# A fused attention and gate block: the last down product moved into the attention stage, with the work around it

## The chip, the cores and the metric

The kernel runs on one core of a Trainium2 chip. The metric is the device time of one execution in microseconds (us). One profiled execution gives the rows that this text reads.

The engines are named as the profile names them: PE is TensorE, PEld its weight loads, DVE is VectorE, ACT is ScalarE, POOL is GpSimd, SP is SyncE, which only issues transfers here.

## What is computed

The inputs are 8 sequences of 512 tokens of width 128, in float32. The layer norm feeds two branches, and the output is `x + s * silu(f)`:

```
xn = layernorm(x)
s  = attention(xn; 16 heads of 8, causal, rotary) @ w_proj + b_proj
f  = (silu(xn @ wg.T) * (xn @ wu.T)) @ wd.T          # hidden 384, the "down" product
y  = x + s * silu(f)                                  # silu(f) is the "gate" of a sequence
```

## The kernel before

Each engine has its own program, and semaphores join them. A batch is one of the 8 sequences (`B = 8`, numbered 0 to 7), with 512 tokens on four tiles of 128 rows. There are two stages.

**The products stage** runs once per batch. ACT normalises, PE transposes and multiplies: gate and up products by three hidden chunks (L884, L892), the rotary halves of Q and K (L898, L900), V (L907), and then, one batch late, the down product of the batch before (`down`, L865, 12 matmuls that the trace counts as 24 records). ACT takes the gate's silu from PSUM (`outer_gate`, L545) and stores it in `gate_all`. DVE multiplies the hidden chunks (L732) and turns Q and K (`rope`, L744, L746, L751). Q and K are split into three bf16 parts by `high_parts` (ACT, L557), `rest_of` (DVE, L737), `mid_parts` (ACT, L561) and `low_parts` (POOL, L431). SP writes the parts of a batch to DRAM with nine transfers (`write_part`, L294), and later loads them back in another layout (`load_aug`, L322).

In the last batch PE also transposes the first group's shifts (L969), which POOL makes in `shift_parts` (L445 to L451) and ACT copies (L573); PE goes on only after that copy.

**The attention stage** runs in steps `step(b, g)`: batch `b`, group `g` of four heads. A step has on PE ten score tiles (`exp_tile`, L920), five tiles for the row maxima two groups ahead (`max_tile`, L939 and L943), and four pieces of values (`values`, L961, from the step before); ACT takes 10 exponentials (L629), DVE the row maxima (L718 to L723), POOL four masks (L481) and the shifts. A step's place in time is told here by its first values piece, L961. SP loads group g+3 at the start of a step, then the shift rows of group g+1 (`shift_rows`, L330), and then what is left. PE ends group 0 of a batch with the projection of the batch two before (L976); DVE adds the bias (`projected`, L801), POOL multiplies by the gate and adds x (`finish`, L498, L501).

The first eight steps, (0,0) to (1,3), also carry leftovers of the products stage: parts of batches 6 and 7, and their 18 writes (`write_last_parts`), of which `LAST_WRITES` says how many each step takes:

```
LAST_WRITES = (0, 4, 7, 10, 13, 16, 16, 18)   # step n issues writes LAST_WRITES[n] to LAST_WRITES[n+1]
```

## Time and profile before

| what | us |
|---|---|
| median of 3 runs | 338.67 (338.6 to 339.87) |
| the profiled execution | 339.77 |
| its span, first to last instruction | 337.8 |
| PE, DVE, ACT, POOL busy | 308.7, 268.9, 243.8, 165.2 |
| mean granted TensorE clock | 0.983 of full |

The span is 1.97 us shorter than the time of the same execution. The profiled execution is 1.10 us above the median. PE is the busiest engine with 91% of the span. The busy share of an engine is a mean over two unlike stages, so what a step is worth is read from its own stretch.

### The profile page before, as it was taken

To read this page: it belongs to the slowest core of one execution; us is meant where nothing else is said; L and a number is where in the kernel's file an instruction comes from. 1 tells how busy PE (TensorE), PEld (TensorE's weight loads), DVE (VectorE), ACT (ScalarE), POOL (GpSimd) and SP (SyncE) were. 2 spreads that over 40 slices of the span, in tenths; PEclk is the share of its full clock that TensorE was granted. 3 is DMA by queue.
4 is the path that set the end of the run, shared out by engine and by line. 5 is a ranking of instruction groups with operands and counts; after the bars stand their busy time and mean duration, and the time that the engine had idled before them with its cause. 6 is when DMAs were issued, how large, how long until landed. Compare 5 with 4: busy or idle time off the path is not lost.

```text
span 337.8 us, 10795 instructions
## 1 busy us (share of the span) xinstructions
PE 308.7 (91%) x3445; PEld 159.5 (47%) x3445; DVE 268.9 (80%) x375; ACT 243.8 (72%) x472; POOL 165.2 (49%) x333
## 2 busy tenths in 40 slices
PE   0799999999999889799999999999999999999872
PEld 0455775465564524334454454454454454454231
DVE  3797567598685779798999999999999999997013
ACT  1548656365543879688988988988988998998930
POOL 5000330320332465645477488478577577567560
PEclk9999999999999769999999999999999999999999
DMA  7900078676343464465344344234334334432102
GB/s 214 254 0 0 20 188 191 165 186 175 91 111 78 113 174 111 120 171 155 92 146 118 99 135 138 83 130 130 94 123 131 102 112 131 112 114 81 58 0 63
DMA packets 40001, 39.77 MB, mean 118 GB/s; under 512 B 7926, under 2 KB 29862, under 8 KB 39974
## 3 DMA queue, kind: packets, MB, share of 16 engines
q1 hardware_dynamic: 39222, 38.54, 41.8%
q10 hardware_dynamic: 752, 0.89, 1.0%
q8 instruction: 15, 0.25, 0.3%
q14 instruction: 12, 0.10, 0.1%
HBM read 20.43 MB, written 18.58 MB: 115 GB/s over the span
## 4 chain that ended last, share of the span: by engine, by line
PE 68%; DVE 8%; SPq 8%; issue 6%; DMA 4%; ACT 4%; POOL 1%; DVEq 0%; POOLq 0%; ACTq 0%
PE o_ps L961 16%; PE bank L920 9%; PE m_ps L943 9%; PE bank L865 6%; PE m_ps L939 5%; PE m_ps L892 4%; PE m_ps L884 4%; SPq L322 3%; PE bank L907 2%; PE m_ps L900 2%; PE o_ps L892 2%; PE m_ps L898 2%; DMA KA<-scratch 2%; DVE rmax L720 2%; PE bank L976 2%
## 5 line engine op out<-in xcount | busy, mean ns | idle before, releaser
L629 ACT ACTIVATE PT<-bank 128x512 f32<-128x512 f32 x320 | 167.2, 601 | 21.0 <-PE bank L920 18.0
L481 POOL TENSOR_SCALAR_AFFINE_SELECT PT<-PT 128x512 f32<-128x512 f32 x128 | 80.0, 638 | 58.1 <-ACT PT L629 58.1
L920 PE MATMUL bank<-QA,KA 51*128 51x384 bf16 (+3 forms) x512 | 98.9, 303 | 1.9 <-DMA QA<-mT 0.9
L961 PE MATMUL o_ps<-PT,Vb 128*32 128x512 f32 (+3 forms) x1024 | 89.2, 445 | 0.2 <-ACT ropc L612 0.2
L718 DVE TENSOR_REDUCE rmax<-m_ps 128x2 f32<-128x1024 f32 x64 | 75.4, 1218 | 4.9 <-PE m_ps L943 4.7
L943 PE MATMUL m_ps<-KA,QA 48*128 48x384 bf16 (+3 forms) x512 | 77.6, 301 | 0.0
L720 DVE TENSOR_REDUCE rmax<-m_ps 128x2 f32<-128x768 f32 x64 | 61.0, 953 | 8.9 <-PE m_ps L943 8.4
L431 POOL TENSOR_TENSOR parts<-rest,parts 128x1024 f32 (+1 forms) x8 | 22.7, 2839 | 84.5 <-ACT parts L561 84.5
L939 PE MATMUL m_ps<-fall,pick 64*128 64x128 bf16 (+1 forms) x640 | 57.9, 211 | 4.7 <-DMA KA<-scratch 2.6
L920 PEld LDWEIGHTS bank<-QA,KA 51*128 51x128 bf16 x512 | 38.3, 95 | 41.7 <-ACT PT L629 29.7
L939 PEld LDWEIGHTS m_ps<-fall,pick 64*128 64x128 bf16 x640 | 29.2, 95 | 33.7 <-issue 13.9
L723 DVE TENSOR_REDUCE rmax<-m_ps 128x4 f32<-128x1024 f32 x32 | 38.6, 1205 | 0.4 <-PE m_ps L943 0.4
L961 PEld LDWEIGHTS o_ps<-PT,Vb 128*32 128x32 f32 x1024 | 22.5, 108 | 26.1 <-issue 19.8
L943 PEld LDWEIGHTS m_ps<-KA,QA 48*128 48x128 bf16 x512 | 33.7, 96 | 0.0
L721 DVE TENSOR_REDUCE rmax<-m_ps 128x2 f32<-128x256 f32 x64 | 26.6, 415 | 0.0
L732 DVE TENSOR_TENSOR PT<-m_ps,PT 128x512 f32<-128x512 f32 x16 | 11.0, 689 | 16.3 <-PE m_ps L892 10.2
L865 PE MATMUL bank<-wdT,PT 128*128 128x128 f32 x192 | 22.7, 275 | 0.0
L865 PEld LDWEIGHTS bank<-wdT,PT 128*128 128x128 f32 x192 | 22.1, 192 | 0.0
L892 PE MATMUL m_ps<-xnT,wuT 128*128 128x512 f32 x32 | 17.8, 640 | 1.1 <-DVE rmax L721 0.7
L884 PE MATMUL m_ps<-xnT,wgT 128*128 128x512 f32 x32 | 17.8, 640 | 0.7 <-ACT xnT L541 0.7
L565 ACT ACTIVATE v_all<-bank 128x512 f32<-128x512 f32 (+1 forms) x8 | 4.8, 598 | 18.6 <-PE bank L907 18.6
L552 ACT ACTIVATE PT<-m_ps 128x512 f32<-128x512 f32 x16 | 9.5, 596 | 8.5 <-PE m_ps L884 8.5
(96 smaller groups left out, 329.4 us busy)
## 6 DMA issues: line engine op xcount, KB each, us to landing
QA<-scratch SPq DMA_DIRECT2D x64, 96.0 KB, 2.6
KA<-scratch SPq DMA_DIRECT2D x64, 96.0 KB, 2.6
stage<-ropc SPq DMA_DIRECT2D x14, 256.0 KB, 2.0
scratch<-parts SPq DMA_DIRECT2D x8, 384.0 KB, 3.9
scratch<-parts SPq DMA_DIRECT2D x16, 192.0 KB, 3.7
scratch<-parts SPq DMA_DIRECT2D x24, 128.0 KB, 2.5
x_all<-in_x SPq DMA_DIRECT2D x4, 512.0 KB, 9.2
scratch<-parts SPq DMA_DIRECT2D x8, 256.0 KB, 3.5
```

Source lines behind the costliest of these rows:

```text
L481: nc.gpsimd.affine_select(out=blk, in_=blk, compare_op=ALU.is_ge, fill=0.0, base=0, pattern=[[0, GH], [1, P]], channel_multiplier=-1).then ...
L629: nc.scalar.activation(dst, src, ACT.Exp, scale=SCALE).then_inc(exp_done, 1)
L718: last = nc.vector.tensor_reduce(top[:, :, t, 3], src[:, :, :], AX.X, ALU.max)
L720: nc.vector.tensor_reduce(top[:, :, t - 2, 2], src[:, :, 0:384], AX.X, ALU.max)
L723: last = nc.vector.tensor_reduce(top[:, :, :, 1], src[:, :, :].rearrange("p r (h k) -> p r h k", h=2), AX.X, ALU.max)
L865: last = nc.tensor.matmul(bank[1][:, u * P:(u + 1) * P], hT[:, c, u * P:(u + 1) * P], wdT[:, c, :], start=(c == 0), stop=(c == HC - 1))
L884: nc.tensor.matmul(gate_at[c], wgT[:, c, :], xnT[:, :], start=True, stop=True).then_inc(gate_done, 1)
L892: nc.tensor.matmul(up_at[c], wuT[:, c, :], xnT[:, :], start=True, stop=True).then_inc(up_done, 1)
L920: last = nc.tensor.matmul(at("exp", g, k)[:, col:col + S - P * j], KA[at_row:at_row + rows, g, h // 2, P * j:P * (j + 1)], QA[at_row:at_ro ...
L939: nc.tensor.matmul(out, pick[rows, f, :], fall[rows, 0:out.shape[1], :], start=(f == 0), stop=False, skip_group_check=True)
L943: last = nc.tensor.matmul(dst[:, r, col:col + P * (i + 1)], QA[HALF * r:HALF * r + ROWS, slot, h, P * i:P * (i + 1)], KA[HALF * r:HALF * r ...
L961: last = nc.tensor.matmul(bank[O_BANK][32 * c:32 * c + 32, P * j:S], Vb[:, j, half, c, gl, :], PT[:, gg % 2, c, KEY_COL[j]:KEY_COL[j] + S ...
```

## The change

- **PE**: the down product of batch 7 leaves the end of the products stage. It runs inside step (0,0), between the transposed shift and the fourth score tile, into the bank of the values. The waits that stood ahead of the attention stage go to where their banks are used.
- **ACT**: the last gate is no silu. `take_last_down` takes tanh(f/2) and f/2 from PSUM, after the third exponential. A one-column exponential in the last batch brings the table load forward. `mid_parts(6)`, `high_parts(7)` and `mid_parts(7)` move to the ends of steps (0,0), (0,1) and (0,3). `copy_projected` takes every projection but the last out of PSUM.
- **POOL**: `make_last_gate` multiplies and adds the two halves, since silu(f) = (f/2) tanh(f/2) + f/2. `bias_gate` adds bias times gate to x, two instructions of 128x512 for each batch; the one of batch b-1 stands behind `low_parts(b)`. `low_parts` of batches 6 and 7 go to the ends of steps (0,1) and (1,0).
- **DVE**: `projected` is gone. `rest_of(7)` goes from step (0,0) to step (0,2).
- **SP**: the 18 writes start in step (0,2) instead of (0,0), and those of batch 7 no longer wait for the landing of those of batch 6.

```diff
-LAST_WRITES = (0, 4, 7, 10, 13, 16, 16, 18)
+LAST_WRITES = (0, 0, 0, 4, 8, 9, 12, 15, 18)
...
             def parts_there(b):
-                wait_apart(sp, parts_written, b * 144, wi_in, 48)
+                if not isinstance(b, int) or b < B - 1:
+                    wait_apart(sp, parts_written, b * 144, wi_in, 48)
                 wait_apart(sp, lo_ready, b + 1, wi_in, 48)
...
+                if isinstance(b, int) and (b, g) in ((0, 2), (1, 1)):
+                    bias_gate(B - 2 + b)
+                if isinstance(b, int) and b < 2:
+                    if (b, g) == (0, 0):
+                        make_last_gate()
+                    if (b, g) in ((0, 1), (1, 0)):
+                        low_parts(B - 2 + b)
...
+            def make_last_gate():
+                pool.wait_ge(outer_out, 2)
+                nc.gpsimd.tensor_tensor(sS[:, :, :], sS[:, :, :], fo[:, :, :], ALU.mult).then_inc(last_product, 1)
+                pool.wait_ge(last_product, 1)
+                nc.gpsimd.tensor_tensor(gate_all[:, NT - TB:NT, :], sS[:, :, :], fo[:, :, :], ALU.add).then_inc(last_gate, 1)
...
+                nc.gpsimd.tensor_tensor(bg[:, :, :], gate_all[:, bass.ds(b * TB, TB), :],
+                                        bias[:, :].rearrange("p (o d) -> p o d", o=1).broadcast_to([P, TB, D]),
+                                        ALU.mult).then_inc(bg_ready, 1)
+                wait(pool, bg_ready, b + 1)
+                x = x_all[:, bass.ds(b * TB, TB), :]
+                nc.gpsimd.tensor_tensor(x, x, bg[:, :, :], ALU.add).then_inc(x_biased, 1)
...
             low_parts(0)
             with pool.Fori(1, B - 2) as b:
                 low_parts(b)
+                bias_gate(b - 1)
             shift_parts(0, 0)
             shift_parts(0, 1)
-            low_parts(B - 2)
+            bias_gate(B - 3)
             attention_steps(pool, step)
...
+                if final:
+
+                    nc.scalar.activation(sink[:, :], mean[:, 0:1], ACT.Exp)
...
-            outer_gate(B - 1)
+
+            def copy_projected(b):
+                wait(act, proj_done, b + 1)
+                act.wait_ge(last_gate, 1)
+                wait(act, f_ready, b)
+                nc.scalar.activation(sS[:, :, :].rearrange("p t d -> p (t d)"), at("proj", 0), ACT.Copy).then_inc(s_ready, 1)
+
+            def take_last_down():
+
+                act.wait_ge(down_done, B)
+                act.wait_ge(roped_ready, B)
+                for dst, function in ((sS, ACT.Tanh), (fo, ACT.Copy)):
+                    nc.scalar.activation(dst[:, :, :].rearrange("p t d -> p (t d)"), bank[O_BANK][:, :], function,
+                                         scale=0.5).then_inc(outer_out, 1)
...
-                    if t == 2 and not later and b == 0 and g == 0:
+                    if t == 2 and not later and b == 0 and g == 2:
                         rest_of(B - 1)
...
-                    if t == 4 and g == 0 and (later or b >= 2):
-                        wait(dve, f_ready, b - 2)
-                        projected(b - 2, at("proj", 0), sS[:, :, :])
...
+                if first:
+                    down(B - 1, bank[O_BANK])
                 exp_tile(b, g, 3)
...
-            down(B - 1)
-
-            pe.wait_ge(turned, 2 * B)
-            pe.wait_ge(v_stored, B)
+
             pe.wait_ge(sg_stored, HC * B)
-            pe.wait_ge(h_ready, HC * B)
+            pe.wait_ge(h_ready, HC * B - 1)
             attention_steps(pe, step)
```

The next two pieces are POOL's program around the end of the products stage: its loop over batches 1 to 5, and the shifts of group (0,0) behind it. Before:

```order
21 L431 TENSOR_TENSOR parts<-rest,parts 128x1024
22 L505 REGISTER_ALU
23 L505 COMPARE_AND_BRANCH
24 L445 CAST msp<-rmax 128x2x8
25 L447 TENSOR_TENSOR rmid<-rmax,msp 128x16
```

And after, where L437 is `low_parts`, L529 and L534 are `bias_gate`, and L451 is the first of `shift_parts`:

```order
21 L437 TENSOR_TENSOR parts<-rest,parts 128x1024
22 L42 REGISTER_ALU
23 L529 ISA
24 L529 TENSOR_TENSOR bg<-gate_all,bias 128x512
25 L534 REGISTER_ALU
26 L534 TENSOR_TENSOR x_all<-x_all,bg 128x512
27 L538 REGISTER_ALU
28 L538 COMPARE_AND_BRANCH
29 L451 CAST msp<-rmax 128x2x8
30 L453 TENSOR_TENSOR rmid<-rmax,msp 128x16
```

Two instructions of 128x512 now stand between the low parts of batch 5 and the shifts of group (0,0).

The next two are PE's program from the last V product into step (0,0). Before:

```order
114 L907 MATMUL bank<-wqkv,xnT 128x128 x4
115 L865 MATMUL bank<-wdT,PT 128x128 x12
116 L939 MATMUL m_ps<-fall,pick 128x64 x4
117 L943 MATMUL m_ps<-KA,QA 128x512 x2
118 L920 MATMUL bank<-QA,KA 128x512 x2
119 L939 MATMUL m_ps<-fall,pick 128x64 x4
120 L943 MATMUL m_ps<-KA,QA 128x512 x2
121 L920 MATMUL bank<-QA,KA 128x512
122 L969 MATMUL bank<-idh,msp 32x128 x2
```

And after, where L958 is V, L971 a score tile, L990 and L994 a tile for the maxima, L1022 the transposed shift and L916 `down`:

```order
114 L958 MATMUL bank<-wqkv,xnT 128x128 x4
115 L990 MATMUL m_ps<-fall,pick 128x64 x4
116 L994 MATMUL m_ps<-KA,QA 128x512 x2
117 L971 MATMUL bank<-QA,KA 128x512 x2
118 L990 MATMUL m_ps<-fall,pick 128x64 x4
119 L994 MATMUL m_ps<-KA,QA 128x512 x2
120 L971 MATMUL bank<-QA,KA 128x512
121 L1022 MATMUL bank<-idh,msp 32x128 x2
122 L916 MATMUL o_ps<-wdT,PT 128x128 x12
```

The down product has moved from the head of the attention stage to behind three score tiles and the shift.

## Rows read from the trace of the kernel before

**Rows 1.** Windows by stage: length; PE, PEld, DVE, ACT, POOL busy; PEclk; DMA; GB/s.

```profile
112.00:122.57 10.57, 8.10 (x69) 3.27 (x63) 8.32 (x10) 10.08 (x17) 4.88 (x9) 0.63 0.49 121
122.57:129.75 7.18, 7.18 (x87) 3.02 (x86) 5.41 (x8) 5.05 (x11) 5.12 (x9) 0.83 0.50 130
135.86:170.26 34.40, 30.80 (x431) 14.73 (x431) 29.93 (x37) 28.12 (x58) 17.13 (x44) 1.00 0.52 142
177.35:203.03 25.68, 25.52 (x377) 12.39 (x376) 24.73 (x31) 22.65 (x47) 17.65 (x40) 1.00 0.40 119
```

**Rows 2.** Timeline, PE: start, length, line; first values pieces of steady steps.

```profile
215.67 1.07 PE L961 MATMUL o_ps<-PT,Vb 128*32 128x512 f32 x8
...
221.74 1.06 PE L961 MATMUL o_ps<-PT,Vb 128*32 128x512 f32 x8
...
228.73 0.64 PE L961 MATMUL o_ps<-PT,Vb 128*32 128x512 f32 x4
```

**Rows 3.** Timeline, PE: last batch, and first tile of the attention stage.

```profile
103.18 0.23 PE L969 MATMUL m_ps<-idh,msp 128*32 128x128 bf16 x2 [0.21 <-POOL msp L451]
...
111.84 0.23 PE L939 MATMUL m_ps<-fall,pick 64*128 64x64 bf16 x4
```

**Rows 4.** Windows around the one fall of the clock, columns as in rows 1.

```profile
112.90:115.00 2.10, 0.60 (x10) 0.15 (x6) 1.79 (x2) 2.09 (x4) 1.54 (x3) 0.94 0.30 73
115.00:124.90 9.90, 9.02 (x66) 3.56 (x68) 7.11 (x8) 8.03 (x15) 4.63 (x9) 0.50 0.57 146
```

**Rows 5.** Waits of SP's queue, 110 to 150 us: total, times, longest.

```profile
SPq L42 <- DMA scratch<-parts: 2.4, 1, 2.4
```

**Rows 6.** Timeline, SP: issue of transfers.

```profile
117.41 3.62 SPq L294 DMA_DIRECT2D scratch<-parts  x4
...
137.44 0.56 SPq L322 DMA_DIRECT2D QA<-scratch  x1
...
140.45 1.61 SPq L330 DMA_DIRECT2D QA<-mT  x2
```

**Rows 7.** Timeline, PE: the start of step (1,0).

```profile
142.76 0.23 PE L939 MATMUL m_ps<-fall,pick 64*128 64x64 bf16 x4 [1.91 <-DMA KA<-scratch]
...
143.39 0.39 PE L920 MATMUL bank<-QA,KA 51*128 51x512 bf16 x2 [0.18 <-DMA QA<-mT]
```

**Rows 8.** Chain that ended last, in order of time: start, length, what.

```profile
13.57 2.07 PE m_ps L884 x2
...
19.05 0.97 PE m_ps L892 x2
...
112.56 1.28 ACT L629
```

**Rows 9.** Timeline, POOL, end of the products stage.

```profile
98.66 3.17 POOL L431 TENSOR_TENSOR parts<-rest,parts 128x1024 f32 x1 [10.16 <-ACT parts L561]
101.78 0.19 POOL L445 CAST msp<-rmax 128x16 bf16<-128x16 f32 x1
```

**Rows 10.** Instruction groups, POOL: count, busy, mean ns, idle before.

```profile
L498 POOL TENSOR_TENSOR rops<-rops,gate_all 128x512 f32<-128x512 f32 x7 | 8.9, 1275 | 1.5 <-DVE rops L801 1.5
```

**Rows 11.** Timeline, ACT: V of the last batch, and seven exponentials.

```profile
109.26 0.60 ACT L565 ACTIVATE v_all<-bank 128x512 f32<-128x512 f32 x1 [2.87 <-PE bank L907]
...
125.15 3.76 ACT L629 ACTIVATE PT<-bank 128x512 f32<-128x512 f32 x7 [0.24 <-PE bank L920]
```

**Rows 12.** Timeline, DVE: rotary instructions.

```profile
73.60 2.50 DVE L751 TENSOR_TENSOR roped<-ropc,rops 128x1024 f32<-128x1024 f32 x1
...
108.37 1.23 DVE L744 TENSOR_TENSOR ropc<-m_ps,cosT 128x1024 f32<-128x1024 f32 x1 [0.77 <-PE m_ps L900]
109.51 1.22 DVE L746 TENSOR_TENSOR rops<-m_ps,sinT 128x1024 f32<-128x1024 f32 x1
```

**Rows 13.** Timeline, DVE: projection in the loop, and the kernel's end.

```profile
201.98 0.69 DVE L801 TENSOR_TENSOR rops<-bank,bias 128x512 f32<-128x512 f32 x1 [0.51 <-PE bank L976]
...
332.92 0.69 DVE L801 TENSOR_TENSOR SU<-m_ps,bias 128x512 f32<-128x512 f32 x1 [2.62 <-PE m_ps L976]
```

More of the change, by code:

```diff
@@ L348, in step @@
                     stage_r(b - 1)
-                if isinstance(b, int) and b == 1 and g == 3:
+                if not isinstance(b, int) and g == 3:
                     sp.wait_ge(parts_written, 144 * B)
@@ L500, in finish, with bias_gate @@
                 wait(pool, sg_ready, b + 1)
+                pool.wait_ge(x_biased, B)
                 nc.gpsimd.tensor_tensor(fo[:, :, :], sS[:, :, :], x_all[:, bass.ds(b * TB, TB), :],
                                         ALU.add).then_inc(f_ready, 1)
+            def bias_gate(b):
+                if isinstance(b, int) and b == B - 1:
+                    pool.wait_ge(last_gate, 1)
+                else:
+                    wait(pool, g_stored, b + 1)
+                wait(pool, x_biased, b)
+                nc.gpsimd.tensor_tensor(bg[:, :, :], gate_all[:, bass.ds(b * TB, TB), :],
[4 more added lines that the diff above has]
+                nc.gpsimd.tensor_tensor(x, x, bg[:, :, :], ALU.add).then_inc(x_biased, 1)
+            pool.wait_ge(consts_in, 9 * 16)
             low_parts(0)
@@ L591, in batch @@
                 store_v(b)
-                if not first:
+                if not first and not final:
                     mid_parts(b - 1)
@@ L858, in transpose_in, with down @@
                 last.then_inc(tp_done, 1)
-            def down(b):
+            def down(b, dst=bank[1]):
                 wait(pe, h_ready, (b + 1) * HC)
-                wait(pe, g_stored, b)
+                if dst is bank[1]:
+                    wait(pe, g_stored, b)
                 for u in range(TB):
                     for c in range(HC):
-                        last = nc.tensor.matmul(bank[1][:, u * P:(u + 1) * P], hT[:, c, u * P:(u + 1) * P],
+                        last = nc.tensor.matmul(dst[:, u * P:(u + 1) * P], hT[:, c, u * P:(u + 1) * P],
                                                 wdT[:, c, :], start=(c == 0), stop=(c == HC - 1))
@@ L1013, in step @@
                     transpose_shift(b, g + 1, at("shift", g))
+                if first:
+                    down(B - 1, bank[O_BANK])
                 exp_tile(b, g, 3)
```

44 lines of the change are left out of this document (28 added, 16 removed).

## The prediction, made before the changed kernel had run

> **What bounds the kernel now.** I read the windows by stage first [rows 1], then the waits at the edges of each stage. In the steady batches PE is busy for 25.52 of 25.68 us and DVE for 24.73 [rows 1]. A plain step takes 221.74 - 215.67 = 6.07 us, one with a projection 6.99, and the other two of a batch 25.68 - 6.07 - 6.99 = 12.62, which is 0.48 over two plain ones [rows 1, 2]. The excess is DVE's reciprocal in step g = 2: DVE has next to no slack in a step.
>
> The first steps are worse. From the start of the attention stage at 111.84 to the first values at 122.57 pass 10.73 us [rows 1, 3]. The next step takes 7.18, and the five from 135.86 to 170.26 take 34.40, which is 4.05 above five plain ones [rows 1]. In this region two things cost time. The clock was at half (0.50, so 1.2 GHz) for 9.90 us [rows 4]. And SP came late: it waited 2.4 us for the landing of batch 6's writes before it could write batch 7's [rows 5], issued the next loads only at 137.44, and PE stood 1.91 us for them at 142.76 [rows 6, 7].
>
> **The change part by part.** The sum is made against the profiled execution (339.77 us), and its differences are then put on the median, 338.67. The 1.10 us between the two cannot be explained from one profile.
>
> *Down out of the border.* PE ends V at 109.22, just before ACT takes it at 109.26 [rows 11], and starts the attention tiles at 111.84 [rows 3]. Without the product between them they start 2.62 earlier.
>
> *Bias times gate on POOL.* Here I look for what is queued behind. In the last batch PE waits for the transposed shifts (L969 at 103.18, released by POOL), and POOL starts them at 101.78, the moment `low_parts(5)` ends [rows 3, 9]. So POOL is already the last link of that chain. The loop's last pass now puts `bias_gate(4)` in between: two instructions of 128x512 at 1.275 [rows 10], plus about 0.2 us of dependency and loop, together 2.76. PE then stands idle from 102.97 to 105.94, and everything behind moves by 2.76. The other seven `bias_gate` lie in idle time of POOL, which waited 10.16 us for its next work in a batch and is busy for 17.65 of 25.68 us in the steady stage [rows 1, 9]; I cost them at nothing. Start of the attention stage: 111.84 - 2.62 + 2.76 = 111.98, so +0.14.
>
> *Step (0,0).* Before, ACT had a silu, a table load of 1.28 [rows 8], ten exponentials at 3.76 / 7 = 0.54 [rows 11], a shift copy and two part copies of about 1 us. Now V is copied from 109.26 + 2.76 to 112.6 [rows 11], and three exponentials and the shift copy end at 115.0, and ACT waits for down. PE can run down only after the rotary reads have freed a bank (110.73 [rows 12], now 113.49), then max tile, score tile and shift, so from 114.2 to 116.9. Tanh and copy end at 118.05, seven exponentials (3.6 to 3.8) at 121.65, and first values can start at 122.45. Against 122.57 the whole step gives back its head start: -0.12 in all, including the +0.14. The table load is hidden in ACT's wait of 2.87 for V [rows 11], and its gain goes to the new wait of 1.9 us for down. Without that cover 1.28 would come back.
>
> *The step after.* Its 7.18 were partly at half clock [rows 1]; at full clock it is 6.07: -1.11. ACT's `mid_parts` ahead of it just fits (ACT is free at 122.6 and 127.9, PE needs 128.4).
>
> *`rest_of(7)` in step (0,2).* It takes 1.1 to 1.2 us of DVE, as the other instructions of its size [rows 12], in a stage where the reciprocal of about 0.5 already cost 0.48. The step goes from 135.86 - 129.75 = 6.11 [rows 1] to about 7.15: +1.04. Before, it lay in step (0,0).
>
> *SP's writes.* A step's fixed issue is 2.5 to 3.0 for loads (from 137.44 to 140.45) and 1.61 for shift rows [rows 6]. Four large writes took 3.62 [rows 6]; for small ones I take 0.65 each, an estimate between that mean of 0.9 and the 0.56 of one load. From the row of step (1,0): PE's tile came 142.76 - 137.44 = 5.32 after the first load's issue, and its score tile 143.39 - 140.45 = 2.94 after the shift rows' issue [rows 6, 7]. The wait of 2.4 is gone. But now four, four, one, three, three and three writes stand in steps (0,2) to (1,3), so SP enters (0,3) 2.2 late, (1,0) 2.8 late, (1,2) 3.2 late and (1,3) 2.1 late, where about 1 to 1.5 is free. Worked through step by step, the five steps' excess over 6.07 is 0.6, 1.1, 0, 1.5 and 0.4, in all 3.6, against 4.05: -0.4. The bounds: if a late SP costs nothing, only the reciprocal's 0.48 is left (-3.6); if each late entry costs in full, 5.1 (+1.1). I take the worked value, since at 142.76 the lateness did cost nearly in full.
>
> *Projection by ACT.* DVE loses 0.69 and a wait of 0.51 per batch [rows 13], so at most 1.2 per batch; at least 0. The two steps that are not plain have 0.48 to spare between them [rows 1, 2], of which the reciprocal takes most; a few hundredths are left for the step behind the projection and for its own. So I take 0.12, six times: -0.75. ACT's copy of 0.6 falls into the time in which it waits for PE's first score tile.
>
> *The end.* DVE's bias addition on the last chain, 0.69 [rows 13], goes, since bias is in x: -0.7.
>
> Sum at full clock: -0.12 - 1.11 + 1.04 - 0.4 - 0.75 - 0.7 = **-2.0**.
>
> *The clock.* In the trace it fell after 2.10 us in which PE was busy for 0.60 [rows 4]. The new stop for POOL leaves PE idle for 3.3 of 3.57 us, in the middle of products that need it. So I expect a fall there that before did not happen. Its price: at the kernel's start such products ran at half speed from 13.57 to 19.05, a pair taking 2.07 and, at the end of it, 0.97 [rows 8]. If a stretch of 5.5 us begins in the middle of the stop, some 3.9 us of work are at half speed, half of it lost: +1.95. Bounds: 0 if it does not fall, and 9.90 / 2 = 4.95 if it stays down as long as in rows 4. I take the start's, because the work is of the same kind.
>
> *DVE against POOL.* One two-input instruction of DVE took 2.50 instead of 1.22 while POOL's `low_parts` ran beside it [rows 12]. `bias_gate(5)` now runs beside `rest_of(6)`, which needs 1.22. Cost on PE's path between 0 and 1.28; DVE has 0.77 of idle time in front of the rotary reads [rows 12]. I take +0.25.
>
> The Trainium skill (SBUF — State Buffer, "SBUF: two separate sides") says that the pair of ports is an exclusive lock, and a DVE instruction with two SBUF inputs and one of GpSimd block each other for a whole instruction. By that rule, the doubled row is what it describes, and all new POOL instructions beside row maxima are free, since those read PSUM.
>
> Total: -2.0 + 1.95 + 0.25 = +0.2. On the median: **338.9 us**.
>
> The Trainium skill (ScalarE: Activation LUTs, "What ACT_TABLE_LOAD costs") has a switch of tables at about 2.66 us with its drain. By that page hiding it would be worth 1.4 more than the row's 1.28, an estimate, and the sum 337.5; but the chain's row has 1.28 and nothing behind it, and the row decides.
>
> **The rivals.**
>
> *The clock holds.* One trace has one fall and cannot tell when the next comes. Against it speaks that PE did more ahead of the fall in rows 4 than it would do in the new stop. Then the 1.95 go: -1.8, so 336.9. If SP's lateness also costs less than worked, as with writes that take 0.65 and never 0.9, 1 to 2 more: 335.5.
>
> *A second cold stretch.* In step (0,0) PE has, after down, 2.6 us of small tiles to do in 4.7 us of ACT's seven exponentials; before, the clock stood at half through that step. If it falls there, the step behind runs as before (7.18) and its neighbour loses too: +1.1 to +2. Time 340.0 to 341, slower. It decides once the clock is at half when step (0,1) begins, as it was before.
>
> *SP's late entries cost in full.* The mechanism is the nine writes of batch 7, which now stand in steps (1,1) to (1,3), beside the moves of batch 0's values. At full price +1.5 on the forecast: 340.4; with a landing slowed by the writes' own bytes 341. It decides if PE waits over 2 us for a transfer in step (1,3).
>
> *The POOL stop is smaller.* If the shifts were not bound by POOL, or the added instructions ran faster, PE would resume at 103.8, the clock would hold, and the kernel would gain 2.0 + 2.76: 333.9. Against it stands the start of L445 right at the end of L431 [rows 9].
>
> **How the numbers follow.** Forecast as summed, one fall of the clock: 0.42. The clock holds: 0.23, split between slightly under and well under the line. Second cold stretch: 0.17. SP at full price: 0.12. POOL stop smaller: 0.06. A measurement of this kernel can tell about 0.5% (1.7 us) from no change. Faster by more holds the last-named case and most of the holding clock: 0.27. Slower by more holds two thirds of the two slow cases and the forecast's own long cold stretches: 0.28. Within: 0.45. The range takes the holding clock with a cheap SP at its low end, 335.8, and the second stretch or SP's full price at its high end, 341.8.
>
> **What would show it.** In the profile after, PE stands about 3 us before the transposed shift in the last batch, released by POOL; if it stands under 1 us, that step is wrong. The granted clock falls to half between 103 and 108 and comes back before the attention stage. ACT waits about 2 us for the moved down product. PE's first values start about 2 us later than before, near 124.5. Step (0,2) takes 7.1 us. SP no longer waits for landed writes, and the excess of the five steps behind is 3 to 4 us, most of it in (1,0) and (1,2). A steady batch takes 25.56. The last chain has one DVE instruction less.

## The result and the profile after

The changed kernel has a median of 346.67 us (343.25 to 348.42) beside 338.98 for the kernel before, a ratio of 1.0195 with a 95% interval of 1.0152 to 1.0237. On a second chip it was 1.0151 (1.0112 to 1.0189). The profiled execution took 343.25 us with a span of 341.5, against 339.77 and 337.8 before: 3.7 us more of span.

The border first. This is PE's timeline in the last batch of the changed kernel: start, duration, engine and line, output<-input, and the idle time before it with its releaser.

```profile
100.77 1.02 PE L935 MATMUL bank<-xnT,wgT 128*128 128x512 f32 x2
104.66 0.23 PE L1022 MATMUL m_ps<-idh,msp 128*32 128x128 bf16 x2 [2.87 <-POOL msp L457]
105.26 1.65 PE L943 MATMUL m_ps<-xnT,wuT 128*128 128x512 f32 x2 [0.36 <-ACT mT L607]
106.70 1.91 PE L935 MATMUL m_ps<-xnT,wgT 128*128 128x512 f32 x2
108.40 1.39 PE L943 MATMUL o_ps<-xnT,wuT 128*128 128x512 f32 x2
109.63 1.02 PE L949 MATMUL m_ps<-xnT,wqk 128*128 128x512 f32 x2
112.34 0.23 PE L990 MATMUL m_ps<-fall,pick 64*128 64x64 bf16 x4
```

The windows of the same stretch, and of two later ones. The column behind POOL's is the granted clock:

```profile
102.00:104.00 2.00, 0.00 (x0) 0.00 (x0) 0.00 (x0) 0.00 (x0) 1.68 (x4) 1.00 0.00 0
104.00:106.00 2.00, 0.98 (x4) 0.58 (x5) 0.00 (x0) 1.07 (x2) 0.98 (x5) 0.93 0.04 8
106.00:108.00 2.00, 2.00 (x4) 0.86 (x3) 0.99 (x2) 0.63 (x2) 1.86 (x3) 0.50 0.03 6
108.00:110.00 2.00, 2.00 (x4) 0.72 (x3) 2.00 (x2) 1.34 (x2) 0.84 (x1) 0.71 0.68 153
...
124.00:126.00 2.00, 2.00 (x19) 1.06 (x17) 0.23 (x1) 1.40 (x4) 1.99 (x3) 0.50 0.07 23
...
154.00:156.00 2.00, 2.00 (x21) 1.06 (x16) 0.25 (x2) 1.16 (x3) 0.12 (x1) 0.50 0.37 131
```

PE waits 2.87 us for POOL where it waited 0.21 before [rows 3], and the products behind run at half clock (1.2 of 2.4 GHz). POOL's timeline shows what it did meanwhile: the two instructions of `bias_gate` behind `low_parts(5)`, and only then the shifts, which before started at once [rows 9].

```profile
97.49 3.15 POOL L437 TENSOR_TENSOR parts<-rest,parts 128x1024 f32 x1 [7.52 <-ACT parts L595]
100.61 1.26 POOL L529 TENSOR_TENSOR bg<-gate_all,bias 128x512 f32<-128x512 f32 x1
102.04 1.26 POOL L534 TENSOR_TENSOR x_all<-x_all,bg 128x512 f32 x1 [0.17 <-POOL bg L529]
103.24 0.20 POOL L451 CAST msp<-rmax 128x16 bf16<-128x16 f32 x1
```

In the attention stage ACT waits for the moved down product (first row), and DVE's `rest_of(7)` stands in step (0,2) (second row, DVE), with a pair of POOL copies beside it that takes 1.53 us (third row, POOL) where the same pair took 0.53 in the kernel before (last row):

```profile
117.70 1.09 ACT L653 ACTIVATE rops<-o_ps 128x512 f32<-128x512 f32 x2 [2.29 <-PE o_ps L916]
...
133.96 1.23 DVE L794 TENSOR_TENSOR rest<-roped,parts 128x1024 f32<-128x1024 f32 x1 [0.43 <-POOL parts L437]
...
133.81 1.53 POOL L475 COPY Vb<-v_all 128x128 f32<-128x128 f32 x2
...
131.06 0.53 POOL L469 COPY Vb<-v_all 128x128 f32<-128x128 f32 x2
```

And PE waits for loads and for shift rows ahead of the first values of (1,1), as the kernel before did one step earlier, at 142.76 [rows 7]:

```profile
150.49 0.23 PE L990 MATMUL m_ps<-fall,pick 64*128 64x64 bf16 x4 [0.95 <-DMA KA<-scratch]
150.54 0.40 PE L994 MATMUL m_ps<-KA,QA 48*128 48x512 bf16 x2
152.31 0.39 PE L971 MATMUL bank<-QA,KA 51*128 51x512 bf16 x2 [1.37 <-DMA QA<-mT]
```

SP's queue ahead of that wait issues four writes and only then the loads:

```profile
143.00 2.75 SPq L299 DMA_DIRECT2D scratch<-parts  x4
145.85 0.53 SPq L328 DMA_DIRECT2D QA<-scratch  x1
146.43 0.42 SPq L328 DMA_DIRECT2D KA<-scratch  x1
```

The whole difference of the two spans, stage by stage, read from the starts of the first products of the last batch, the first attention tile, the first values piece of each step, and the end. The 2.84 us of products between batch 7's first product and the stop are the same in both and are left out.

| stretch | before | after | difference |
|---|---|---|---|
| up to batch 7's first product | 100.13 | 98.95 | -1.18 |
| the stop for POOL | 0.21 | 2.87 | +2.66 |
| transposed shift to first attention tile | 8.66 | 7.68 | -0.98 |
| first tile to first values of (0,1) | 10.73 | 10.55 | -0.18 |
| to (0,2) | 7.18 | 7.51 | +0.33 |
| to (0,3) | 6.11 | 7.77 | +1.66 |
| to (2,0), five steps | 34.40 | 35.67 | +1.27 |
| to (2,2), two steps | 13.23 | 14.07 | +0.84 |
| to (8,0), the steady part | 142.18 | 141.78 | -0.40 |
| to the end of the span | 12.13 | 11.81 | -0.32 |

The first row is taken as no effect of the change. The changed kernel's profile has the first products at full clock (a pair at 13.56 takes 1.13 us), where the kernel before begins at half (2.07 [rows 8]). Of the 20 profiles of this study 9 begin at full clock and 11 at half, without regard to the kernel. Batch 7's first product stands between 98.95 and 99.37 in the 9, and between 99.20 and 100.70 in the 11. In its second profile the changed kernel had a span of 345.4, and the first values of (0,1) at 123.28.

### The profile page after: what moved, and what is told of

Its sections match the earlier page's. It is cut to its first block, busy times and chain, and to the rows that moved or that the text cites. A ratio compares the mean times of both kernels' runs of the same rounds, so it can differ in the third digit from the quotient of the medians.

```text
span 341.5 us, 10840 instructions
## 1 busy us (share of the span) xinstructions
PE 306.7 (90%) x3445; PEld 159.1 (47%) x3445; DVE 265.9 (78%) x367; ACT 248.0 (73%) x481; POOL 188.2 (55%) x351
## 4 chain that ended last, share of the span: by engine, by line
PE 54%; DVE 13%; SPq 10%; issue 9%; ACT 5%; DMA 5%; POOL 2%; DVEq 1%; POOLq 0%; ACTq 0%
PE o_ps L1014 13%; PE bank L971 7%; PE m_ps L994 7%; PE bank L916 4%; PE m_ps L935 4%; PE m_ps L943 4%; PE m_ps L990 3%; ACT PT L679 3%; SPq L299 3%; DVE rmax L780 3%; SPq L328 3%; DVE rmax L777 3%; DMA bias<-in_b_proj 2%; PE o_ps L943 2%; SPq L336 2%
## 5 line engine op out<-in xcount | busy, mean ns | idle before, releaser
L971 PE MATMUL bank<-QA,KA 51*128 51x384 bf16 (+3 forms) x512 | 98.9, 301 | 4.3 <-DMA QA<-mT 2.5
L994 PE MATMUL m_ps<-KA,QA 48*128 48x384 bf16 (+3 forms) x512 | 78.1, 299 | 0.0
L990 PE MATMUL m_ps<-fall,pick 64*128 64x128 bf16 (+1 forms) x640 | 58.8, 210 | 5.7 <-DMA KA<-scratch 2.1
L971 PEld LDWEIGHTS bank<-QA,KA 51*128 51x128 bf16 x512 | 38.1, 95 | 44.4 <-ACT PT L679 31.6
L437 POOL TENSOR_TENSOR parts<-rest,parts 128x1024 f32 (+1 forms) x8 | 21.7, 2709 | 65.7 <-ACT parts L595 65.7
L990 PEld LDWEIGHTS m_ps<-fall,pick 64*128 64x128 bf16 x640 | 29.6, 95 | 32.8 <-issue 11.6
L994 PEld LDWEIGHTS m_ps<-KA,QA 48*128 48x128 bf16 x512 | 34.2, 95 | 0.0
L916 PE MATMUL bank<-wdT,PT 128*128 128x128 f32 x168 | 20.0, 276 | 0.7 <-DVE PT L789 0.7
L916 PEld LDWEIGHTS bank<-wdT,PT 128*128 128x128 f32 x168 | 19.3, 192 | 1.0 <-DVE PT L789 1.0
```

The source lines that it names most:

```text
L916: last = nc.tensor.matmul(dst[:, u * P:(u + 1) * P], hT[:, c, u * P:(u + 1) * P], wdT[:, c, :], start=(c == 0), stop=(c == HC - 1))
L971: last = nc.tensor.matmul(at("exp", g, k)[:, col:col + S - P * j], KA[at_row:at_row + rows, g, h // 2, P * j:P * (j + 1)], QA[at_row:at_ro ...
L990: nc.tensor.matmul(out, pick[rows, f, :], fall[rows, 0:out.shape[1], :], start=(f == 0), stop=False, skip_group_check=True)
L994: last = nc.tensor.matmul(dst[:, r, col:col + P * (i + 1)], QA[HALF * r:HALF * r + ROWS, slot, h, P * i:P * (i + 1)], KA[HALF * r:HALF * r ...
```

## The experiments

All ratios are against the kernel before on the same chip, 5 rounds each, with 95% intervals.

**The stop taken out** (e1).

```diff
             with pool.Fori(1, B - 2) as b:
-                low_parts(b)
                 bias_gate(b - 1)
+                low_parts(b)
```

> The changed kernel with one line moved: in POOL's loop bias_gate(b-1) stands ahead of low_parts(b), so that in the last batch nothing lies between low_parts(5) and the shifts for which PE waits. Theory T (POOL's stop and the cold clock behind it are the largest part of the loss): PE's wait for POOL in front of the transposed shift goes from 2.87 us to under 0.3, no window before the attention stage shows a granted clock of 0.50, the first values piece starts 3 to 5 us earlier than 122.89, and the median falls from 346.7 to 340 to 343. Rival L (the loss lies in the late parts and writes, the stop is made up later): the median stays within 1.5 us of 346.7. Rival K (the clock falls anyway, later): the stop goes, but the stretch at half clock moves behind it, and 2 us at most are won.

Measured: 341.41, ratio 0.9999 (0.9960 to 1.0038). The wait is 0.22, the first values start at 118.77, and the clock stays at 1.00 until 147. PE's row, and a window behind it:

```profile
102.25 0.23 PE L1022 MATMUL m_ps<-idh,msp 128*32 128x128 bf16 x2 [0.22 <-POOL msp L457]
...
104.00:106.00 2.00, 2.00 (x6) 0.80 (x6) 1.75 (x2) 1.34 (x3) 1.92 (x2) 1.00 0.03 6
```

One line moved takes back the whole loss, within the interval. But by the sum of the prediction the kernel without stop and fall should be 4.5 us faster than the kernel before (0.2 - 2.76 - 1.95), and it breaks even. The steps with the late parts and writes stay long (table below).

**The stop alone** (e2), added to the kernel before:

```diff
             with pool.Fori(1, B - 2) as b:
                 low_parts(b)
+                two_more(b - 1)      # two instructions of 128x512, result unused
```

> The kernel before with two more POOL instructions of 128x512 behind low_parts in the loop, where the change has its bias_gate; their results are used by nobody, and the output is that of the kernel before. It is the stop alone. Theory T: PE waits 2.5 to 3 us for POOL in front of the transposed shift of the last batch, the granted clock falls there, and the median rises by 3.5 to 5, to 342 to 344. The prediction's own sizes (2.76 and 1.95) give 343.4. Rival (the stop costs its own length and the clock doesn't fall, or falls only instead of the later stretch): +2.8, 341.5. Rival (a later wait takes it up): under +1.

Measured: 345.65 beside 340.39, ratio 1.0174 (1.0143 to 1.0204): 5.3 us by the medians, more than the 3.5 to 5 that I expected. That is as much as the whole change costs. From batch 7's first product to the first attention tile pass 16.05 us, before 11.71: 2.64 of stop and 1.70 of slow products.

**Half the stop** (e9): only the first of the two instructions.

```diff
+                one_more(b - 1)      # in place of two_more
```

> e2 with one of its two extra POOL instructions left out, so the stop at the border is half as long; its result is used by nobody. e2 was at 1.0174 (5.9 us), of which 2.6 to 2.9 are the stop itself. Theory C (the rest, some 3 us, is the clock that falls in the stop, and a shorter stop doesn't make it fall): +1.0 to +1.8, ratio 1.003 to 1.006, no window of 102 to 112 with a granted clock under 0.9. Rival (the clock falls here as well): +3 to +4, 1.009 to 1.012. Rival (all costs are in proportion): +2.9, 1.0087, half of e2's.

Measured: 342.36 beside 340.24, ratio 1.0050 (1.0030 to 1.0071). PE waits 1.42, the stretch behind takes 8.65 as before, and the clock is 1.00 there. Half the stop costs 2.1 us by the medians and 1.7 by the ratio, the whole one 5.3 and 5.9. The times alone hardly exclude a cost in proportion; that the clock did not fall at the border is read from the rows.

```profile
104.49 0.23 PE L980 MATMUL m_ps<-idh,msp 128*32 128x128 bf16 x2 [1.42 <-POOL msp L453]
```

**The stop filled** (e12 with six idle products, e13 with three, and e14, the changed kernel with three).

```diff
                         if b == B - 1:
+                            for _ in range(3):       # e12: range(6)
+                                nc.tensor.matmul(m_ps[0][:, 0, :], wgT[:, 0, :], xnT[:, :], start=True, stop=True)
                             transpose_shift(0, 0, m_ps[0][:, 0, :])
```

> e2 (the kernel before with the stop of two POOL instructions, 1.0174) with six idle products of 128x512 on PE in the stop: they write a bank that the next product overwrites, and nobody reads them. Six take 2.6 us at full clock, less than the 2.85 that PE stands there, so the stop itself stays as long and only its clock is held up. Theory C (the stop costs its 2.65 to 2.9 us, and the remaining 3 of e2's 5.9 are the clock that falls in it): no window between 102 and 112 under 0.95, and the ratio falls from 1.0174 to 1.007 to 1.010. Rival (the remaining 3 us come from what the later start meets in the attention stage): 1.015 or more. Rival (the clock falls in the first attention step in any case, and the stop's fall only adds to it): the same as theory C in time, with the stretch of 0.50 still there around 120.

> e12 with three idle products in place of six. In e12 six took 5.31 us, not 2.6 (an idle product of this form is two matmul instructions of 0.43), so the stop grew from 2.85 to 5.3 us; three take 2.6 and fit into it. Still, e12's profile gives the parts: from the transposed shift to the first attention tile 8.66 us, as in the kernel before, against 10.36 in e2, so the fall of the clock costs 1.70 there, and the stop 2.64. Theory C: with three, the shift stands at the same place as in e2, the stretch behind it takes 8.66, no window from 102 to 112 shows less than 0.95, and the ratio is 1.0174 - 0.0050, so 1.011 to 1.0135. Rival (a fall at the border spares one later, so that holding the clock is worth less than 1.70 in the median): 1.015 or more.

> The changed kernel with the same three idle products in its stop for POOL; nobody reads them. The stop of 2.87 us stays, its clock is held up. Theory C: 1.70 us less than the changed kernel's 1.015 to 1.0195, so 1.010 to 1.0145. Rival (the clock then falls in the first attention step, which in the changed kernel's profile has a stretch of 0.50 from 123 on in any case): within 0.3% of the changed kernel.

e12 measured 1.0182 (1.0155 to 1.0209). It did not test what it was meant to: I had taken a product for one record of 0.43, but it is two, so six took 5.31 us and outlasted the stop. e13 fits. PE's timeline in e13, and its windows beside e2's:

```profile
102.00 2.74 PE L904 MATMUL m_ps<-xnT,wgT 128*128 128x512 f32 x6
104.94 0.23 PE L985 MATMUL m_ps<-idh,msp 128*32 128x128 bf16 x2 [0.20 <-POOL msp L453]
105.54 1.13 PE L908 MATMUL m_ps<-xnT,wuT 128*128 128x512 f32 x2 [0.36 <-ACT mT L587]
...
113.60 0.23 PE L955 MATMUL m_ps<-fall,pick 64*128 64x64 bf16 x4
```

```profile
106.00:108.00 2.00, 2.00 (x6) 0.95 (x5) 1.05 (x2) 1.35 (x3) 0.41 (x2) 1.00 0.05 13
108.00:110.00 2.00, 2.00 (x6) 0.82 (x5) 1.37 (x2) 0.16 (x1) 0.00 (x0) 1.00 0.54 123
```

The windows of e2:

```profile
106.00:108.00 2.00, 2.00 (x4) 0.99 (x5) 0.72 (x2) 1.25 (x2) 0.61 (x3) 0.72 0.06 11
108.00:110.00 2.00, 2.00 (x3) 0.67 (x2) 1.11 (x1) 0.60 (x1) 0.00 (x0) 0.50 0.39 89
```

From the shift to the first tile: 8.66 in e13, 10.36 in e2. So a clock that is held up is worth 1.70 us there. In the whole time e13 has 1.0134 (1.0094 to 1.0174) against e2's 1.0174, and e14 has 1.0102 (1.0047 to 1.0158) against 1.0151. Both point the same way with about 1.5 us, but the intervals overlap, so the medians alone don't settle it; the rows do. In e14 the shift to the first tile takes 5.98 against 7.68.

**The second half of the change** (e3): e1 with parts, `rest_of(7)` and writes where they were.

```diff
-LAST_WRITES = (0, 0, 0, 4, 8, 9, 12, 15, 18)
+LAST_WRITES = (0, 4, 7, 10, 13, 16, 16, 18)
...                                     # high_parts(7), rest_of(7), mid_parts(7) back in (0,0),
+            low_parts(B - 2)           # low_parts(7) in (0,1)
             bias_gate(B - 3)
             attention_steps(pool, step)
```

> e1 with the parts of batches 6 and 7, rest_of(7) and batch 7's nine writes where the kernel before has them; the landing wait stays out, and the moved down product stays in. Theory T with L as its second part: step (0,2) goes back from 7.5 us to 6.1, (0,3) from 7.8 to 6.2, step (1,1) from 8.5 to about 7, so 3 to 4 us less than e1: 337 to 339. Rival (the late places are as good as the early ones, since then step (0,0) and (0,1) get the work back): within 1 us of e1. Rival (the moved down product is what costs in (0,0)): first values of (0,1) no earlier than 122.5 and the time not under 339.

> e3 once more, the other half of the comparison with e5: 0.998 to 1.003 by theory D, 0.994 to 0.998 by the rival. A second profile shows whether the first one, whose time was 2.6 us under its own median, missed a cold stretch that most executions have: by theory D there is a stretch of 0.50 of 4 us or more from 118 to 128.

Measured: 340.01 (1.0010, 0.9977 to 1.0042), again 340.02 (1.0011, 0.9986 to 1.0036). I expected 337 to 339 and missed: by the ratios e3 is no better than e1 (0.9999), as the first rival had it. The late steps are short again, but the first values come at 121.66, and the step after takes 8.16 because the clock is at half from 120 to 127. In step (0,0) ACT now also has the gate's two instructions, ahead of its part copies, and PE stands behind that chain: ACT's `high_parts(7)`, DVE's `rest_of(7)`, row maxima, PE. Its rows in e3, one of each engine's timeline:

```profile
115.86 1.08 ACT L592 ACTIVATE parts<-roped 128x1024 bf16<-128x1024 f32 x1
...
116.97 1.22 DVE L792 TENSOR_TENSOR rest<-roped,parts 128x1024 f32<-128x1024 f32 x1 [1.09 <-ACT parts L592]
...
119.45 0.23 PE L988 MATMUL m_ps<-fall,pick 64*128 64x64 bf16 x4 [1.09 <-DVE rmax L776]
```

**Only the writes late** (e7): e3 with the change's `LAST_WRITES`.

```diff
-LAST_WRITES = (0, 4, 7, 10, 13, 16, 16, 18)
+LAST_WRITES = (0, 0, 0, 4, 8, 9, 12, 15, 18)
```

The wait until all 18 writes have landed moves with them, from step (1,3) to step (2,3).

> e3 with the writes of batches 6 and 7 at the late places of the change (none in steps (0,0) and (0,1), then 4, 4, 1, 3, 3, 3), the parts computed early as in e3. It separates the writes from the parts: e1 has both late, e3 both early. In the profiles e1 loses to e3 0.4 in (1,1) to (1,1)'s end at 8.43 against 7.30, 7.44 against 6.08, 7.67 against 6.51, 7.04 against 6.54 and 7.94 against 7.08: 5 us in five steps. Theory W (SP's late writes cause it): e7 shows these five steps as e1 does, and the time is 3 us or more above e3 with a first step like e3's. Rival P (the late parts on DVE, ACT and POOL cause it): e7 stays within 1.5 us of e3 and the five steps are as in e3.

Measured: 345.42, ratio 1.0154 (1.0120 to 1.0189), 1.44% or 4.9 us above e3. Theory W holds: late writes cost this much when the parts are computed early. SP's queue in e7, which issues in order: three writes of batch 7 take 3.60 us, and the loads of KA stand behind them.

```profile
155.72 3.60 SPq L299 DMA_DIRECT2D scratch<-parts  x3
159.42 0.56 SPq L328 DMA_DIRECT2D QA<-scratch  x1
160.03 0.78 SPq L328 DMA_DIRECT2D KA<-scratch  x1
160.85 0.42 SPq L328 DMA_DIRECT2D QA<-scratch  x1
161.32 0.42 SPq L328 DMA_DIRECT2D KA<-scratch  x1
```

PE's tile comes 4.68 us after the issue of the first of these loads, no more than the 5.32 of [rows 6, 7]. So the loads were late because they were issued late, not because they landed slowly. PE in e7, waiting for the last of them:

```profile
164.10 0.23 PE L988 MATMUL m_ps<-fall,pick 64*128 64x64 bf16 x4 [1.80 <-DMA KA<-scratch]
164.15 0.40 PE L992 MATMUL m_ps<-KA,QA 48*128 48x512 bf16 x2
164.91 0.39 PE L969 MATMUL bank<-QA,KA 51*128 51x512 bf16 x2 [0.36 <-DMA QA<-mT]
```

Over 140 to 185 us, PE's waits for transfers (those over 0.3 us) add up to 1.6 in e3's profile and 4.5 in e7's, and e7 has a stretch at half clock behind the longest of them (0.50 from 166 to 169) that e3 has not.

The steps by kernel, each from one first values piece to the next (us), with the first values of (0,1). A column has the name of the first values that end the stretch; the prediction names the same stretch by the step that begins it, so its step (0,1) is the column (0,2):

| | (0,1) at | (0,2) | (0,3) | (1,0) | (1,1) | (1,2) | (1,3) | (2,0) | (2,1) |
|---|---|---|---|---|---|---|---|---|---|
| before | 122.57 | 7.18 | 6.11 | 8.33 | 6.97 | 6.39 | 6.48 | 6.23 | 7.09 |
| after | 122.89 | 7.51 | 7.77 | 6.42 | 8.51 | 7.39 | 6.86 | 6.49 | 8.01 |
| after, second profile | 123.28 | 7.09 | 7.77 | 6.38 | 8.49 | 7.51 | 7.55 | 7.85 | 7.92 |
| e1, no stop | 118.77 | 6.34 | 7.78 | 6.39 | 8.43 | 7.44 | 7.67 | 7.04 | 7.94 |
| e7, writes late | 122.02 | 7.33 | 6.54 | 7.16 | 8.19 | 6.07 | 8.40 | 7.51 | 7.52 |
| e3, all early | 121.66 | 8.16 | 6.16 | 6.50 | 7.30 | 6.08 | 6.51 | 6.54 | 7.08 |
| e5, down back | 121.08 | 6.95 | 6.10 | 6.84 | 7.92 | 6.38 | 6.48 | 6.25 | 7.07 |
| e10, one step later | 118.61 | 8.64 | 7.12 | 6.10 | 7.84 | 6.06 | 6.52 | 7.80 | 6.94 |
| e11, second profile | 119.32 | 8.17 | 7.41 | 6.17 | 6.88 | 6.06 | 6.74 | 6.07 | 6.98 |

**The single gains** (e4: the kernel before without the landing wait; e5: e3 with the down product, its gate and the table load back at the border; e6: e5 with the landing wait).

```diff
             def parts_there(b):                                  # e4
-                wait_apart(sp, parts_written, b * 144, wi_in, 48)
+                if not isinstance(b, int) or b < B - 1:
+                    wait_apart(sp, parts_written, b * 144, wi_in, 48)
...
+            outer_gate(B - 1)                                    # e5 and e6, ACT
...
+            down(B - 1)                                          # e5 and e6, PE
```

> The kernel before with one wait less: batch 7's writes no longer wait until the writes before them have landed. The prediction puts the lateness of SP at 4.05 us less what is left by other work. Theory T: SP's wait of 2.4 us goes, loads are issued 2.4 earlier than 137.44, PE's wait of 1.91 for them at 142.76 goes, and the median falls by 1.5 to 2.5, to 336.5 to 337.5. Rival (the nine writes themselves are the cost, not the wait): step (1,0) stays at 7.5 us or more and the median falls by under 0.7.

> e3 with the last down product, its gate and the table load back between products and attention. What is left of the change: bias times gate (ahead of low_parts), the projection taken out by ACT, no landing wait. The runs so far: e3 at 1.001 of the kernel before, e4 (no landing wait alone) at 0.9986. Theory T (moving down costs what it brings: in e3 the first step is at half clock and the next takes 8.16 us against 7.18): e5 is 1 to 3 us faster than the kernel before and no slower than e3: 337.5 to 339.5 beside a 340.4. Rival (the moved product brings its 2.6 us in most executions, and e3's profile shows a bad one): e5 is slower than e3 by over 1 us.

> e5 once more, beside e3 on one chip, since the two were measured on different ones (0.9932 and 1.001). They differ only in the moved down product with its gate and table load. Theory D (moved into a step that still holds batch 7's parts, it costs about 2.5 us): e5 at 0.991 to 0.995 and e3 at 0.998 to 1.003. Rival (the difference was the chips'): within 0.4% of each other.

> e5 with the landing wait kept: the kernel before with bias times gate early on POOL and the projection taken out by ACT, nothing else. The prediction puts this at -0.75 for six steps behind a projection and -0.7 at the end. From the traces so far: the step behind a projection takes 6.07 instead of 6.14, seven times, and the last two stages 0.3 less. Theory T: -0.5 to -1.2 against the kernel before. Rival (the prediction's bound of 1.2 per batch is nearer): -2 or more. Rival (the twelve added POOL instructions cost DVE's two-input instructions beside them): 0 to +1.

Measured: e4 0.9986 (0.9963 to 1.0009), e5 0.9932 (0.9905 to 0.9960) and 0.9962 (0.9936 to 0.9988), e6 0.9965 (0.9936 to 0.9995). For e4 I expected 1.5 to 2.5 us and got 0.8, with an interval that includes no change. Column (1,0) falls from 8.33 to 6.77, but (1,1) grows from 6.97 to 7.52. e6 is 1.1 us, near the prediction. e5 beats the kernel before twice. Beside e3 on one chip it is 0.5% better by the ratios and 1.3 us (0.4%) by the medians, at the edge of my rival's 0.4% and short of the theory's 2.5 us; the first pair, on two chips, has 0.8%. Moving down into a step that still holds the parts seems to cost 1 to 2.6 us; the size is not settled.

**The changed kernel again** (after_again).

> The changed kernel itself once more, beside its variants on one chip. Its profiled run started with the products of batch 0 at full clock from 13.56 us on, where every other profile shows them at half until 17 or 19 us, so it had some 1.3 us of luck. Expected: 345.5 to 347.5 beside a 340.4 for the kernel before, ratio 1.015 to 1.02, and in the new profile the wait of 2.9 us for POOL in the same place, with the clock at 0.50 behind it.

Measured: 345.70, ratio 1.0151 (1.0112 to 1.0189), with the same 2.87 in the same place.

**Where the writes stand** (e8, on e5; e10, on e3 with batch 7's parts one step later; e11, on e10).

```diff
-LAST_WRITES = (0, 4, 7, 10, 13, 16, 16, 18)       # e5
+LAST_WRITES = (0, 7, 10, 13, 15, 15, 15, 18)      # e8
+LAST_WRITES = (0, 6, 9, 9, 13, 15, 15, 18)        # e10, high_parts(7) ends (0,0), rest_of and mid_parts in (0,1)
+LAST_WRITES = (0, 6, 9, 9, 12, 14, 15, 17, 18)    # e11
```

> e5 (0.9932 of the kernel before) with the same 18 writes in other steps: 7, 3, 3, 2, 0, 0, 3 in the seven steps from (0,0) on, where e5 has 4, 3, 3, 3, 3, 0, 2. In e5's profile SP issues without a pause from 133 to 150 us, and PE stands 1.25 us for a load of KA at 147.18 and 0.46 for shift rows at 148.09; steps (1,0) and (1,1) take 6.84 and 7.92. Theory W (it is the place of the writes in SP's queue that costs): with three writes less ahead of the loads issued at 141.55, those waits fall below 0.5 us, the two steps take 13.2 or less together against 14.76, and the time falls by 1 to 2 us against e5: 0.987 to 0.990. Rival (the first step's seven writes make the loads behind them late, and PE waits in (0,2) instead): within 0.3% of e5 or slower. Rival (the bytes of the writes cost, not their place): no change.

> e3 (down moved into the first step, bias times gate ahead) with the parts of batch 7 only one step later than in e3, not two or three: high_parts at the end of (0,0), rest_of and mid_parts in (0,1), low_parts in (0,2), and the writes 6, 3, 0, 4, 2, 0, 3 in the seven steps from (0,0) on. The first step is then as light as in e1 (first values at 118.77) and the writes are early as in e3. Theory D (the moved product pays once the first step holds neither parts nor late writes behind it): the first values of (0,1) at 118.8 to 119.5, and 1 to 3 us less than e3, near or under e5: 0.990 to 0.995. Rival (rest_of in a step with a full set of row maxima costs 1 to 1.6 wherever it stands, and the step behind pays): within 0.4% of e3's 1.001. Rival (the clock falls in another place instead): first values as early as in e1, and the time still 1.000 or more.

> e10 (0.9933) with batch 7's nine writes more evenly behind the parts: 6, 3, 0, 3, 2, 1, 2, 1 in the eight steps from (0,0) on, where e10 has 6, 3, 0, 4, 2, 0, 3. In e10's profile PE stands 1.74 us for KA at 147.23 behind four writes at 137.94, and 1.02 and 0.44 at 167.00 and 167.88 behind three writes at 159.63; step (2,0) takes 7.80 where e5, with two writes in (1,2), has 6.25. Theory W: step (2,0) falls to 6.3 or less, step (1,1) from 7.84 to 7.3 or less, together 1.5 to 2 us: 0.988 to 0.990. Rival (the added write in (1,1) and in (1,3) costs as much where it stands now): within 0.3% of e10's 0.9933. Rival (a write anywhere between (1,1) and (1,3) costs more than its issue, as in e7): slower than e10 by over 0.5%.

> e11 once more, since its ratio of 0.9855 had an interval from 0.9796 to 0.9914 and its runs went from 333.17 us at a mean clock of 0.999 to 342.37 at 0.979, and since its profile fell on a long run. If the gain over e10 (0.9933) is real: 0.983 to 0.990, and again runs below 334.5 whose clock is 0.99 or more. If it was luck with the clock: 0.991 to 0.995.

Measured: e8 0.9959 (0.9935 to 0.9984). The waits went from the columns (1,0) and (1,1) (12.59 for the two, as expected) to (0,2) at 7.92, (0,3) at 6.65 and (2,0) at 7.68, and nothing was won: my rival, not my theory. e10 0.9933 (0.9906 to 0.9961), 2.6 us under e3, with the first step as light as hoped. PE still waits behind four writes; the row of e10:

```profile
147.23 0.23 PE L988 MATMUL m_ps<-fall,pick 64*128 64x64 bf16 x4 [1.74 <-DMA KA<-scratch]
```

e11 measured 334.62, ratio 0.9855 (0.9796 to 0.9914), and again 336.08, ratio 0.9887 (0.9860 to 0.9914). It beats the kernel before by 1.5 and 1.1%, and the changed one with it. The second set has no run below 334.5, where I had expected some (its lowest is 335.17), so the smaller gain is the safer figure. In its second profile that wait is 0.76:

```profile
146.87 0.23 PE L988 MATMUL m_ps<-fall,pick 64*128 64x64 bf16 x4 [0.76 <-DMA KA<-scratch]
```

## Why the prediction was wrong, step by step

The forecast was 338.9 with a range from 335.8 to 341.8. The time was 346.67. Steps have the prediction's names here.

- **The stop for POOL: right.** 2.87 us of wait, 2.66 more than before, forecast 2.76. The border without down gave 2.68 back (8.66 to 5.98 in e14, at full clock), forecast 2.62.
- **The fall of the clock: right in place, and near in size partly by luck.** The rows have 1.70 lost, forecast 1.95. But it falls after PE has resumed, and stays at half from 105.7 to 109.1, where I took 5.5 us from the middle of the stop. The two errors nearly cancel. The rival in which the clock holds falls.
- **Step (0,0): right.** ACT waits 2.29 for down (forecast 1.9), the table load of 1.28 lies in its idle time, and the step gives 0.18 back after the first tile. First values stand at 122.89, or 124.1 without the head start of 1.18; forecast 124.5.
- **Step (0,1): half wrong.** It did not fall to 6.07 but took 7.51 and 7.09. A second cold stretch lies in it (0.50 in 124 to 126), the rival that I had at 0.17. Without the stop (e1) it takes 6.34.
- **`rest_of(7)` in (0,2): mis-sized.** Forecast +1.04, measured +1.66 (7.77 or 7.78 in all four profiles with the late parts). It waits 0.43 for `low_parts(6)`, which the change put beside it, and POOL's copies of Vb beside it take 1.53 for 0.53. The Trainium skill (SBUF — State Buffer, "SBUF: two separate sides") describes the ports that DVE and GpSimd share as an exclusive lock, taken for a whole instruction by a DVE instruction with two SBUF inputs. By that rule POOL loses up to the 1.23 of `rest_of(7)`, and the trace agrees with 1.00.
- **SP's writes: this step failed.** I had -0.4, and +1.1 as the worst case. The five steps' excess over 6.07 was 5.32 in the first profile and 7.43, 6.62 and 8.04 in the second one, e1 and e14, against the 3.6 that I worked out and 4.05 before. In the first profile it lies as 0.35, 2.44, 1.32, 0.79 and 0.42, forecast 0.6, 1.1, 0, 1.5 and 0.4. The step behind them, (2,0), lost another 0.9 and 0.8. So the term of -0.4 came out at +2.2 and +4.2 in the two profiles, and with nothing but the writes moved e7 costs 4.9 us. I priced each step by how late SP enters it and took 1 to 1.5 as free, as if a late step left the next one untouched.

  But SP had no pause to spare: in e5, with the writes at the old places, it issues from 133 to 150 without one, and in the changed kernel from 133.9 to 153.2. A write costs it 0.57 to 1.2, in the changed kernel 0.79 in the mean, where I took 0.65. And the clock falls again behind the waits that this makes (0.50 in 154 to 156). PE's waits for transfers between 140 and 185 us add up to 2.67 before, 3.48 and 5.68 in the two profiles after.

  My point of decision for the rival, over 2 us of transfer waits in (1,3), was reached in e7 (1.80 and 0.36). In the changed kernel's first profile the waits lie at the start of (1,1); its second has more of them, at the starts of (1,3) and (2,0):

```profile
166.63 0.23 PE L990 MATMUL m_ps<-fall,pick 64*128 64x64 bf16 x4 [1.12 <-DMA KA<-scratch]
...
174.14 0.23 PE L990 MATMUL m_ps<-fall,pick 64*128 64x64 bf16 x4 [1.13 <-DMA KA<-scratch]
```

- **The late parts and the late writes: not priced together.** The 4.9 of e7 is no price to add to the changed kernel. e1, with both late, and e3, with both early, measure alike (0.9999 and 1.0010), while e7 has only the writes late. So late parts give back about what late writes cost. In the profiles e1 is 4.7 us ahead of e3 at the first values of (0,2), because its first step is light, and 1.8 behind it at those of (2,1). e10 and e11 keep a light first step and have the writes early, and they alone of the kernels with the moved product beat the kernel before.
- **Projection by ACT: right, when alone.** e6's steady part is 0.69 shorter (141.49 for 142.18), forecast 0.75 (six times 0.12 is 0.72). In the changed kernel it is 0.40, since the stretches that end at (3,0) and (3,1) take 6.21 and 7.07 instead of 6.06 and 6.99 and give some of it back; all kernels with the moved product show this, and its cause stays open.
- **The end: right up to the last write.** From DVE's last chain to the write's issue 1.55 for 2.17 us, -0.62, forecast -0.7. Of this the span keeps 0.32, since it ends 3.0 us after that issue where it was 2.7.
- **DVE against POOL at the border: nothing.** `rest_of(6)` took 2.30 in the first profile and 1.88 in the second (1.32 in e1 and e14), forecast +0.25. But DVE still waits 0.95 and 0.81 for PE ahead of the rotary reads, and PE has no gap over 0.1 us from the wait for the shift copy to V. The stretch of 7.68 is e14's 5.98 and the 1.70 of the clock, with nothing left for this.
- **From one profile to the median.** The span's difference is 3.7, that of the medians 7.7. The profiled execution was the shortest of its five; the other four have a lower mean clock (0.970 to 0.979 against 0.985), so they hold more time at half speed. The second profile, 347.20 with a span 7.6 above that of the kernel before, shows where such time lies: it is 3.9 longer than the first, 2.1 of it in the five steps of late writes, 0.6 in the steady part and 1.2 in the end, where the clock is at half from 337 to 340. Likewise e2 costs 5.3 by the medians where the border's rows show 4.3, and e13, whose clock is held there, 4.6 for a stop of 2.6. Why it is not 2.6 stays open.

Summed without the head start, the trace has 4.88 us: border and clock +1.68 (forecast +2.09), step (0,0) -0.18 (-0.26), steps (0,1) to (2,0) +4.18 (-0.47, from -1.11, +1.04 and -0.4), the rest -0.80 (-1.45), lock 0 (+0.25). Nearly the whole miss in the profile is the third term: 1.4 is the cold step (0,1), 0.6 is `rest_of(7)`, and 2.6 the steps with the late writes (4.6 in the second profile). Both slow rivals, which the forecast took one at a time, came together. In the medians the stop is short by another 0.6 to 1.2 (e2: 5.3 or 5.9 for 4.7).

## What to carry to other kernels

Before work is put behind the last instruction of a queue, look who waits for the instruction after it: here one line moved ahead of `low_parts` was worth 5 us. In a queue that is never idle, transfers cannot be priced step by step, because a late step leaves the next one late; spread them by what the queue has free, and measure the spread. Two moves that meet in the same steps, here the late parts and the late writes, are to be priced and measured as a pair. A stop of PE is to be priced with the slow products behind it, and a shorter one can be nearly free of that part.

## What the runs showed that I had not expected

- The loss from a stop is more than its length: 1.21 us of it cost 2.1 by the medians (e9), 2.64 cost 5.3 (e2). At the border itself e9 lost no clock and e2 lost 1.70.
- The number of cold stretches differs between executions of one program. In e3's second set the four runs at a mean clock of 0.988 or 0.989 lie at 336.78 to 339.04, three at 0.973 at 340.67 to 341.64. Both of e3's profiles (337.39 and 336.78) fell on its shortest execution, so the profiles alone made e3 look as good as e5.
- SP's time for a write is no constant: three took 3.60 in e7 at 155.72, and four 2.74 at 141.43.
- DVE and POOL slow each other both ways: 2.30 for 1.22 on DVE at 107.62, 1.53 for 0.53 on POOL at 133.81. In e10 and e11 `rest_of(7)`, one step earlier, takes 1.90.
